# A fused attention and mixture-of-experts block: eight copies that blank a DRAM scratch are issued at another place

**Profiler page.** How to read it: one execution, slowest core, us unless ns; L and a number is a source line. 1 busy time by engine, 2 the same in 40 slices (tenths; PEclk the granted TensorE clock), 3 DMA queues, 4 the chain that set the end, 5 groups by cost and what they waited for, 6 DMA issues and landing times.

```text
span 882.1 us, 15473 instructions
## 1 busy us (share of the span) xinstructions
PE 767.3 (87%) x4923; PEld 669.4 (76%) x4923; DVE 628.7 (71%) x1187; ACT 364.1 (41%) x754; POOL 629.1 (71%) x422
## 2 busy tenths in 40 slices
PE   4289999999999999748898787899999999999773
PEld 3168888888888788637695655778999999998671
DVE  5329999999999999958578455224666666667882
ACT  4313323414142311128578152444555656565330
POOL 1686999999999999640373677775677765557881
PEclk9689999999999999869999998999999999999997
DMA  5861313131313142037052111122455554556694
GB/s 168 313 204 25 72 24 72 25 72 25 80 34 76 31 137 48 1 93 260 29 168 64 43 52 46 52 77 79 151 155 162 155 164 146 162 151 217 207 305 175
DMA packets 63466, 99.66 MB, mean 113 GB/s; under 512 B 26160, under 2 KB 36672, under 8 KB 63008
## 3 DMA queue, kind: packets, MB, share of 16 engines
q1 hardware_dynamic: 51584, 70.95, 26.4%
q0 software_dynamic: 10944, 26.23, 10.8%
q10 hardware_dynamic: 864, 1.57, 0.5%
HBM read 64.11 MB, written 35.67 MB: 113 GB/s over the span
## 4 chain that ended last, share of the span: by engine, by line
PE 40%; DVE 4%; ACT 4%; issue 3%; POOL 3%; DMA 1%; ACTq 0%; POOLq 0%; SPq 0%; DVEq 0%
PE ps L993 13%; PE ps L961 6%; PE ps L952 5%; PE ps L982 3%; PE ps L984 3%; PE ps L983 3%; POOL results_scratch L871 2%; PE ps L970 2%; ACT feed_space L1073 2%; PE ps L941 1%; PE ps L922 1%; PE ps L1001 1%; DMA results_scratch<-feed_space,feed_ex 1%; PE ps L914 1%; PE ps L932 1%
## 5 line engine op out<-in xcount | busy, mean ns | idle before, releaser
L227 POOL TENSOR_TENSOR attend_qk_prod<-attend_qkv 128x2048 f32<-128x2048 f32 x64 | 237.7, 3813 | 46.1 <-ACT attend_qkv L308 33.0
L574 PE MATMUL ps<-attend_qk_prod,ident 128*128 128x256 f32 x896 | 200.6, 384 | 17.3 <-DMA attend_qk_prod<-attend_qk_prod 17.3
L574 PEld LDWEIGHTS ps<-attend_qk_prod,ident 128*128 128x128 f32 x896 | 172.1, 193 | 42.2 <-DMA attend_qk_prod<-attend_qk_prod 17.7
L871 POOL DMA_INDIRECT results_scratch<-feed_space,feed_ex x142 | 142.4, 1003 | 78.4 <-DVE feed_space L1385 47.2
L857 POOL DMA_INDIRECT slots_scratch<-feed_h_rows,feed_slot x128 | 127.3, 995 | 92.0 <-DVE feed_slot L1290 53.7
L1103 ACT ACTIVATE feed_space<-ps,b 128x256 f32<-128x256 f32 x284 | 111.4, 474 | 122.6 <-PE ps L984 122.5
L427 DVE TENSOR_TENSOR attend_pv_prod_dve<-ps,attend_qkv 128x2048 f32<-128x2048 f32 x48 | 107.9, 2275 | 0.0
L434 DVE TENSOR_REDUCE attend_sums<-attend_pv_prod_dve 128x128 f32<-128x2048 f32 x48 | 107.7, 2271 | 0.0
L982 PE MATMUL ps<-feed_x_split,w_high 128*128 128x256 f32 x284 | 87.9, 310 | 8.6 <-issue 7.0
L993 PE MATMUL ps<-feed_w,feed_space 128*128 128x128 f32 x688 | 84.8, 277 | 2.2 <-issue 2.2
L308 ACT ACTIVATE attend_qkv<-ps 128x384 f32<-128x384 f32 x64 | 29.8, 484 | 136.0 <-PE ps L557 136.0
(11 more groups left out here) (228 smaller groups left out, 1320.9 us busy)
## 6 DMA issues: line engine op xcount, KB each, us to landing
feed_w<-in_w_parts SPq DMA_DIRECT2D x43, 256.0 KB
slots_scratch<-in_blank SPq DMA_DIRECT2D x8, 1153.8 KB, 19.0
feed_ex<-slots_scratch SPq DMA_DIRECT2D x71, 130.0 KB, 2.2
attend_qk_prod<-attend_qk_prod POOLq DMA_DIRECT2D x16, 512.0 KB, 4.5
mod_rows<-in_w_parts SPq DMA_DIRECT2D x28, 256.0 KB, 2.8
attend_x<-in_x SPq DMA_DIRECT2D x8, 512.0 KB, 5.1
o_scratch<-attend_out SPq DMA_DIRECT2D x8, 512.0 KB, 4.1
merged<-in_x SPq DMA_DIRECT2D x8, 512.0 KB, 4.0
```

Of the source, the lines that this page charges most:

```text
L227: nc.gpsimd.tensor_tensor(qk_prod[c % QK_RING][:, :, :, :], q.unsqueeze(3).to_broadcast([P, D, H, H]), kk.unsqueeze(2).to_broadcast([P, D, ...
L574: last = nc.tensor.matmul(score[g][:, j, :], ident[:, :], flat(qk_prod[c % QK_RING][:, d, :, :]), start=d == 0, stop=d == terms - 1)
L871: nc.gpsimd.indirect_dma_start(scr["results"], bass.IndirectOffsetOnAxis(ap=to(ex[m % RX])[:, q, :], axis=0), y[b][:, q, :], None).then_in ...
```

**Old kernel.**

| what | before |
|---|---|
| median of 3 runs | 885.44 us (884.49 to 887.79) |
| the profiled execution, its span | 883.99 us, 882.1 us |
| mean granted TensorE clock | 0.959 |
| busy, 200 to 250 us: PE, DVE, POOL | 48.51, 48.74, 47.57 of 50 us |
| busy, 30 to 40 us: PE, DVE, POOL | 0.00, 5.94, 5.91 of 10 us |
| DMA, 30 to 40 us and 40 to 50 us | 392 and 352 GB/s |
| granted clock, 30 to 50 us; 100 to 350 us | 0.50; 1.00 |
| blanking copies | 8 of 1153.8 KB, median 19.0 us to landing |
| stores of a batch, issued at | 104.57, 144.96, 185.49, 226.03, 266.55, 307.09, 347.21 us and 381.4 us |
| GpSimd's first four products are done at; its wait at 68.7 us | 35.9 us (24.69 + 11.22); 0.99 us |
| folding transfers around the first store, issued at | 99.20 and 118.89 us |

**Task.**

```python
def reference(x, ..., c, wmod):                       # x [8, 1024, 128] f32
    mod = (silu(c) @ wmod).reshape(8, 6, 1, 128)      # sa, ca, ga, sb, cb, gb
    h = layernorm(x) * (1 + ca) + sa
    Q, K, V = proj(h, Wq), proj(h, Wk), proj(h, Wv)   # [n, 16, s, 8]
    # 'nqhd,nkhd->nhqk', with q and k the 16 heads: the scores are 16x16 for each token
    attn = softmax(einsum('nqhd,nkhd->nhqk', Q, K) / sqrt(8))
    x = x + ga * (einsum('nhql,nlhd->nqhd', attn, V).reshape(8, 1024, 128) @ Wo.T + bo)
    h = layernorm(x) * (1 + cb) + sb
    # top 2 of 8 experts for each token, hidden size 512, and a shared expert
    x = x + gb * mixture_of_experts(h, gate_w, w1, w2, ws1, ws2, ...)
    return x
```

**Change tried.** The eight copies no longer stand ahead of the loop in SyncE's program. One follows the store of each of the first six batches, and the last two follow the loop, ahead of the first loads for the second half. Each still moves an eighth of the rows (2272 of 18176), and the wait for all eight still ends SyncE's part of `attend`.

```diff
--- before.py
+++ after.py
@@ -146,6 +146,7 @@
         x_dram = io["x"].rearrange("n (p c) e -> n p c e", c=C)
 
         o_dram = scr["o"].rearrange("n h (p x) -> n p h x", p=P)
+        slot_parts, blank_parts = (a[0:SPARE].rearrange("(n r) e -> n r e", n=NB) for a in (scr["slots"], io["blank"]))
         block = ctx.enter_context(nc.Block())
 
         def steps(engine, batch):
@@ -184,9 +185,6 @@
                 sp.dma_start(kept[name][:, :], io[name].partition_broadcast(P)).then_inc(kept_in, 16)
             sp.dma_start(kept["ws2"][:, :, :], io["ws2"].rearrange("(c p) d -> p c d", p=P)).then_inc(kept_in, 16)
             sp.dma_start(flat(kept["b1T"][:, :, :]), io["b1T"]).then_inc(kept_in, 16)
-            for i in range(8):
-                part = slice(i * SPARE // 8, (i + 1) * SPARE // 8)
-                sp.dma_start(scr["slots"][part], io["blank"][part]).then_inc(blanked, 16)
 
             def batch(t, b, more=True):
                 if more:
@@ -195,10 +193,15 @@
                     sp.dma_start(x[b][:, :, :], x_dram[t + 2]).then_inc(x_in[b], 16)
                 sp.wait_ge(norm_v, 2 * t + 2)
                 sp.dma_start(o_dram[t], out[b][:, :, :, :].rearrange("p h c d -> p h (c d)")).then_inc(stored[b], 16)
+                if more:
+
+                    sp.dma_start(slot_parts[t], blank_parts[t]).then_inc(blanked, 16)
 
             with sp.Fori(0, NB // 2 - 1) as i:
                 for b in range(2):
                     batch(2 * i + b, b)
+            for part in range(NB - 2, NB):
+                sp.dma_start(slot_parts[part], blank_parts[part]).then_inc(blanked, 16)
             for b in range(2):
                 sp.wait_ge(stored[b], 16)
             for n in range(2):
```

**Estimate beforehand.** GpSimd, VectorE and TensorE, each busy 95% or more during attention, were taken to carry any early delay to its end. Regaining 20 us less 1 us for the copies gave 19 us: 866.5 us, range 863.5 to 873 us.

**Outcome.** The edit saved 0.77% of the run time.

| what | before | after |
|---|---|---|
| median of the launch | 886.87 us (884.49 to 887.79, 6 runs) | 880.02 us (877.67 to 881.21, 6 runs) |
| ratio after / before, 95% interval | | 0.9923 [0.9903, 0.9944] |
| profiled execution, its span | 883.99, 882.1 us | 881.07, 879.2 us |
| first folding transfer: issued, TensorE starts on it | 23.88, 44.08 us | 24.24, 33.24 us |
| store of the first batch issued | 104.57 us | 94.13 us |

The account below looks back on a forecast made before the run.

Parts of the forecast that it names:

- The cause of the delay: Start of attention: eight blanking copies issued ahead hold TensorE's first folding transfer until 44.1 us, a delay carried to attention's end.
- TensorE then ends the first scores near 39.5 us, so VectorE starts about 20 us earlier: Start of attention: with the transfer landed before GpSimd's four products at 35.9 us, VectorE's first row maximum gains about 20 us.
- The landing near 29 to 30 us: Start of attention: the first folding transfer should land near 29 to 30 us; TensorE waited for it until 44.1 us before.
- Nothing big is ahead of the first transfer: Start of attention, after the change: no large transfer precedes the first folding transfer, which normally lands 4.5 us after its issue.
- gets back 12.1 + 1.0 + 6.9 = 20 us: GpSimd's waits early in attention, including 12.1 us on its full ring and 6.9 us at 80 us, were to vanish.
- No cost in the steady batches: Copies of about 3.3 us behind each batch's store mostly miss the folding transfers; both engines keep 40.5 us a batch.
- May delay one folding transfer by 1 to 2 us: End of attention: the last three copies in a row, about 10 us with second-half loads behind, may delay one transfer 1 to 2 us.

**Why the prediction was right in its direction and wrong in its size.**

- **The cause of the delay was right.** It was said that the eight copies hold up the first folding transfer, and that attention as a whole waits for it. TensorE's start on it moved from 44.08 to 33.24 us, and attention moved with it. This is the main cause of the measured 6.9 us (886.87 to 880.02): the first folding transfer landed 10.8 us earlier, with which the first store came 10.4 us earlier, and 4.2 us were given back near the end of attention. With two of the copies put back ahead it landed 5.8 us later again, the first store 5.4 us later, and the launch took 881.41 us where the kernel before took 884.95 us on that chip.
- **The step that failed: "TensorE then ends the first scores near 39.5 us, so VectorE starts about 20 us earlier".** It was 47.6 us (33.24 + 14.38), and VectorE started 11.7 us earlier. I tied the end of the scores to GpSimd's fourth product at 35.9 us, as if TensorE only followed GpSimd. But TensorE begins only when the folded chunk has landed, and then has 56 matrix instructions to do, 15.24 us in the trace before, 14.38 us after. Start and duration stood in one row. Landing at 29.5 us and 15.2 us of work would have given 44.7 us, and 14.6 us less than before: 5.4 us of the 20 us were never there.
- **The landing near 29 to 30 us was off too.** It was 33.2 us, which took another 3.7 us off the gain. "Nothing big is ahead of the first transfer" overlooked the load of x, 512 KB, which moved from behind the copies to 0.6 us ahead of the transfer. With that load held back until the transfer had landed, TensorE started at 29.66 us and the launch took 875.13 us.
- **GpSimd "gets back 12.1 + 1.0 + 6.9 = 20 us" was wrong in two of three terms.** The 12.1 us shrank to 0.9. The 1.0 us became 1.4 us, and the 6.88 us stayed. In that wait GpSimd stands for a projection that TensorE does only behind the second group's scores, 13.84 us of work after the change (12.59 us before). It doesn't measure how late the transfer was. That both sums came to 20 us was no confirmation: each took the same false end of TensorE's work for given. GpSimd got back 11.2 us of the first wait, lost 0.4 us in the second and began its products 0.4 us later, which is the 10.4 us by which attention moved.
- **No cost in the steady batches was right.** The copies fall between two folding transfers, and the six batches take 202.53 us with them and 202.52 us without.
- **"May delay one folding transfer by 1 to 2 us" was the right place and too small a size.** The transfer took 9.3 us instead of 4.5. That cost 4.18 us where the sum had 1 us, of which 2.26 us is the wait of TensorE and the most of the rest its clock, which fell after the wait (0.83 in that stretch instead of 1.00). With the last two copies held back, attention's end took 78.66 us again. With this added to the kernel that held back the load of x, the launch went from 875.13 to 871.94 us.

The forecast was 866.5 us with 863.5 to 873 us as the range, and 880.02 us was measured. By the two traces the sum is 10.4 - 4.2 = 6.2 us, and the launch shows 6.9 us.

**What to carry to other kernels.**

A wait that goes away is worth only how much earlier the waiting engine's own work ends: take the start from the transfer's landing and add the duration that stands in the same row, before reading the next engine's gain from its wait. Two engines that give the same gain confirm nothing if both hang on one assumed time. When a block of transfers is moved, list what is then next in the queue ahead of the transfer that matters (here a load of 512 KB), and look at the place where several of the moved ones fall together (here three copies in 3 us).

**What the runs showed of the hardware.**

- A transfer issued by GpSimd (512 KB) landed in 4.5 us alone. It took 5.6 us with small loads from SyncE beside it, 9.0 us with a load of 512 KB as well, 14.6 us with two copies of 1154 KB and 20.2 us with eight, of which six were issued after it. The two engines' transfers share one set of DMA engines. The Trainium skill says so in "DMA: Bandwidth & Descriptors", section "Issuing engines are not separate DMA queues", and the traces agree. The same page, section "Queues, rings and completion order", says that a DMA engine takes the queues in turns, packet by packet. That fits a part of what was seen: the copies kept the queue busy until near 60 us, and the transfer was through at 44.1 us. The DMA view of the kernel before, 30 to 44 us (queue, kind: packets, MB, share of 16 engines; q1 has SyncE's transfers, q0 GpSimd's) shows what share it got meanwhile:

```profile
q1 hardware_dynamic: 222, 4.99, 88.6%
q0 software_dynamic: 136, 0.49, 17.6%
```

  The packets of q1 held 22 KB each (4.99 MB / 222) and those of q0 3.6 KB (0.49 MB / 136). The transfer moved at 35 GB/s (0.49 MB / 14 us) beside 356 GB/s of the copies. In number of packets the turns were nearer to even, though not equal. Turns are not the whole of the delay: of the late transfer near the end of attention, issued at 310.98 us, no packet ran before 315 us, while SyncE's queue moved 1.2 MB. In an undisturbed one, issued at 270.45 us, 32 packets ran between 271.5 and 272.5 us. What held the first packets back, no run shows.
- In the small operation of VectorE on 128x8 elements before the first batch, the row of before says 8.15 us, where the least of its eight instances took 0.17 us. It ended within 0.1 us of GpSimd's three products beside it (35.94 and 35.91 us), and after the change likewise (9.39 us; 36.30 and 36.27 us). The Trainium skill, "SBUF — State Buffer", section "SBUF: two separate sides", says that VectorE and GpSimd share a pair of ports, which one of them holds for a whole instruction while the other is blocked. The traces agree as far as the ends go, and two runs show it further: where the first folding transfer landed early enough for a fourth product to follow the three without a wait, VectorE's row took until the end of the fourth (39.66 us, and the fourth 39.62 us, in the kernel that held back only the load of x). So the wait here outlasts single instructions of GpSimd (3.7 us each), which the section's "whole instruction" doesn't say. No run took GpSimd's products away.
- TensorE's clock fell to half for some microseconds after it had stood (in the kernel after, 0.50 in 32 to 37 us, after it had stood until 33.24 us, and 0.50 in 321 to 324 us, after it had stood until 320.46 us). The same wait of 2.3 us brought a fall in one profile (7.11 us for the 24 instructions) and none in another (5.42 us).
